# Two graph layers: layer 0 split by columns, panel 7 summed by rows, layer 1 unrolled with beta on the diagonal

## The chip, the cores and the metric

One core of a Trainium2 chip. The metric is the device time in microseconds (us), median of three runs. "The span" is from the first to the last instruction of one profiled execution.

## What is computed

```python
# layer 0, N = 4096, F = 128
A_hat = A + eye(N);  deg = sum(A_hat, axis=1);  d = where(deg > 0, rsqrt(deg), 0)
x = layernorm(x + (d[:, None] * A_hat * d[None, :]) @ x @ W.T + b)
# layer 1
scale = 1 / (sum(A, axis=1) + beta)
x = layernorm(x + scale[:, None] * (A @ x + beta[:, None] * x) @ kernel + bias)
```

A is 4096 x 4096 float32, 64 MB, so it can't be kept on chip and is read for each layer.

## The kernel before, in words

A is cut into 8 x 8 blocks of 512 x 512, 1 MB each, laid out as 128 partitions x 2048. Block (J, I) multiplies the features of row block J and adds to the output of row block I, which has a PSUM bank of its own. "Panel I" is all blocks (J, I); its sum over J gives the degrees of row block I, hence `dinv` and the scaled features y of that block. So (J, I) can be multiplied once its own transfer is there and panel J has been summed.

A block is multiplied in one of two ways. **Native**: 4 float32 matmuls of 128x128 by 128x512, seen as 8 records. **Split**: ScalarE copies half a block (128x1024) to float32r as `hi_a`, VectorE subtracts to get `lo_a`, and TensorE does 12 matmuls, hi x hi, hi x lo and lo x hi for four tiles; each buffer of `hi_a` and `lo_a` holds half a block, and there are 4 of each (`NHI`, `NLO`). Layer 1 is all split. In layer 0 all (7, I) and the (6, I) of odd I are split, 12 blocks, and 52 are native (`SPLIT`).

Layer 0 runs in stages t. Stage t loads panel t; VectorE adds its 8 blocks one by one into `part` (L553, `degree`), adds the identity to the diagonal block (L559), folds the sum in two steps (`fold`, L577 and L578), TensorE sums over partitions with `ones` (`sum_degrees`, L804), VectorE copies the result (`save_rowsum`, L582 to L587), GpSimd takes the power -0.5 (L393, L395), VectorE scales the features (`scale_features`, L595) and, for split columns, makes `hi_y` and `lo_y` (L601, L602) and adds the bias to `feat` (L607). Those last steps of panel t-1 stand in VectorE's queue at loads 1 and 2 of stage t. TensorE in stage t multiplies two blocks (J, t), then all (t-1, I), then other (J, t), and then sums the degrees of panel t, all in the order of its queue. Blocks that wait too long for their y are dropped and loaded again (`KEEP`); there are 12 slots for the whole run, 4 in memory later used for x1 and scaled features, and 3 in memory later used for results of layer 0. A planner (`place_blocks`) walks uses and loads and writes down the slot and the semaphore counts that each load waits for on SP's queue; a split block's slot is free when `lo_a` has been made.

The last output blocks of layer 0 are finished one after the other, (7, I) last in each. Behind each: ScalarE copies the bank to `agg` (`copy_out`, L442), TensorE projects with the weights (`project`, L812), VectorE adds the residual (L616), takes statistics (L627) and moments (L639), GpSimd computes `vareps`, `negmean`, `rstd` (a power) and `shift` (L401 to L408), ScalarE normalises (L449) and copies to hi (L459), VectorE makes lo (L650).

Layer 1 has 8 steps s of 8 blocks; the epilogue of step s-1 runs in pieces between the halves of step s: residual in halves 4 to 7, statistics in 8 and 9, moments in 10, normalise on ScalarE in 13 and 14. `beta * x` is made by ScalarE (`self_term`, L504, L506) and added on TensorE by an identity matmul (L846) ahead of the last block; the bias is added to a copy (`biased`, L703). Steps 2 to 7 are a loop on each engine. Panel 7's blocks are still in slots when layer 1 begins and serve step 0. All engine queues are in order.

Of the kernel before, what the change touches and what calls it, by code (L numbers as in the profile page):

```python
# [11 lines left out]
HALF = T // 2 * B  # L30
SLOTS = 12
STAGING_SLOTS = 4
RESULT_SLOTS = 3
KEEP = [4] * 5 + [3, 3, 2]
SAVE_AT, SCALE_AT = 1, 2

RESIDUAL_AT = 4
STATS_STEP = 2
PIECES = T + T // STATS_STEP + 1
SELF_AT = 6  # L40
BIAS_AT = 14
NORMALISE0_AT = (0, 6, 11)
NORMALISE_AT = 13
PROJECT_AT = 0

BEHIND = 2
BETWEEN = [0, 1, 0, 1, 1, 1, 1]
EARLY = 2
AHEAD = 2


SPLIT = {(7, I) for I in range(8)} | {(6, I) for I in (1, 3, 5, 7)}
SPLIT_Y = sorted({J for J, I in SPLIT})
NHI, NLO = 4, 4
# [3 lines left out]

FINAL = [I for I in range(LAST) if LAST - I <= KEEP[LAST]] + [I for I in range(LAST) if LAST - I > KEEP[LAST]]
STORES = 2  # L60
SPARE = 4


class Use:


    def __init__(self, J, I):
        self.J, self.I, self.native = J, I, (J, I) not in SPLIT


class Load:


    def __init__(self, J, I, degree_pos):
        self.J, self.I, self.degree_pos = J, I, degree_pos
        self.waits = {}


def layer0_uses():

    stages = []
    for t in range(LAST):
        first = list(range(min(2, t - 1))) if t > 1 else []
        late = [t - 2, t - 1] if t == LAST - 1 else []
        rest = [J for J in range(t) if J not in first + late]
        stages.append([Use(J, t) for J in first] + [Use(t - 1, I) for I in range(t - 1, -1, -1)] + [Use(J, t) for J in rest])  # L90
    t = LAST
    stages.append([Use(J, t - 1) for J in late] + [Use(t - 1, I) for I in range(t - 1, -1, -1)])
    natives = [5, 6, 0, 1, 2, 3, 4]
    behind = [Use(J, t) for J in natives[:BEHIND]]
    natives = natives[BEHIND:]

    ending = []
    for n, I in enumerate(FINAL):
        ending.append(Use(t, I))
        ending += [Use(J, t) for J in natives[:BETWEEN[n]]]  # L100
        natives = natives[BETWEEN[n]:]
    ending.append(Use(t, t))
    assert not natives
    return stages, behind, ending


def layer0_loads():

    stages = []
    for t in range(NP):  # L110
        loads = [Load(J, t, J) for J in range(t)]
        again = [Load(t - 1, I, None) for I in range(t - 1, -1, -1) if t - 1 - I > KEEP[t - 1]]
        loads = loads[:2] + again + loads[2:]
        loads += [Load(J, t, J) for J in range(t, NP)]
        stages.append(loads)
    again = [Load(LAST, I, None) for I in FINAL if LAST - I > KEEP[LAST]]
    return stages, again
# [7 lines left out]
def place_blocks():  # L125

    stages, behind, ending = layer0_uses()
    load_stages, again = layer0_loads()
    uses = [u for stage in stages for u in stage] + behind + ending
    loads = [l for st in load_stages for l in st] + again  # L130
    native = split = 0
    for n, u in enumerate(uses):
        u.position = n
        if u.native:
            u.index, native = native, native + 1
        else:
            u.index, split = split, split + 1

    reuse = [Use(J, LAST) for J in FINAL + [LAST]]
    for n, u in enumerate(reuse):  # L140
        u.native, u.index, u.position = False, split + n, len(uses) + n
    next_panel = [Load(J, LAST - 1, None) for J in range(NP)] + [Load(J, LAST - 2, None) for J in range(SPARE)]
    position_of = {(u.J, u.I): u.position for u in uses + reuse}
    staging_from = next(u.position for u in uses + reuse if not u.native) - AHEAD
    results_from = ending[0].position
    until = {}
    for n in range(SLOTS + STAGING_SLOTS + RESULT_SLOTS):
        until[n] = len(uses) + NP + 1 if n < SLOTS else staging_from if n < SLOTS + STAGING_SLOTS else results_from
    free = [(s, {}) for s in sorted(until, reverse=True)]
    held, dropped, queue = {}, [], uses + reuse  # L150
    taken = {n: 0 for n in until}
    position = 0
    staging_waits = {"native": 0, "degrees": 0}
    for n, l in enumerate(loads + next_panel):
        drops = l.degree_pos is not None and l.J - l.I > KEEP[l.J]

        last_use = next((u.position for u in stages[l.I + 1]), 0) if drops else position_of[(l.J, l.I)]
        if n >= len(loads):
            last_use = len(uses) + NP
        while True:  # L160
            fits = [f for f in free if last_use < until[f[0]]]
            if fits:
                break
            if dropped and dropped[0].degree_pos >= 1:
                d = dropped.pop(0)
                free.append((d.slot, {"degrees": degree_count(d.I, d.degree_pos)}))
                continue
            u = queue[position]
            b = held[(u.J, u.I)]
            u.load = b  # L170
            position += 1
            if u.I == LAST and u in uses:
                continue
            waits = {"native": u.index + 1} if u.native else {"split": 2 * u.index + 2}
            if u in reuse:
                waits |= {"native": before.index + 1 for before in uses if before.native and (before.J, before.I) == (u.J, u.I)}
# [3 lines left out]
            del held[(u.J, u.I)]  # L180
# [5 lines left out]
        if SLOTS <= l.slot < SLOTS + STAGING_SLOTS and l.degree_pos is not None:  # L186
            staging_waits["degrees"] = max(staging_waits["degrees"], degree_count(l.I, l.degree_pos))
        if drops:
            dropped.append(l)
        else:  # L190
            held[(l.J, l.I)] = l
    for u in queue[position:]:
        u.load = held[(u.J, u.I)]
    staging_waits["native"] = sum(u.native for u in uses[:staging_from])
    return stages, behind, ending, load_stages, again, reuse, next_panel, split, staging_waits


def two_gnn_layers(nc, x, adj, w0t, b0, w1, b1, beta, out):
    f32, f32r = mybir.dt.float32, mybir.dt.float32r
    ALU, ACT = mybir.AluOpType, mybir.ActivationFunctionType  # L200
    stages, behind, ending, load_stages, again, reuse, next_panel, splits0, staging_waits = place_blocks()

    odd = {l.J: l for l in next_panel if l.I == LAST - 1}
    even = odd | {l.J: l for l in next_panel if l.I == LAST - 2}

    ctx = ExitStack()
    with ctx:
# [5 lines left out]

        blocks = sb("blocks", [P, SLOTS, T * B])
        feat = sb("feat", [P, NP, T * F])

        others = [J for J in range(NP) if J not in SPLIT_Y]
        hi_y, lo_y = (sb(n, [P, len(SPLIT_Y), T * F], f32r) for n in ("hi_y", "lo_y"))
        with nc.sbuf_tensor("result_slots", [P, RESULT_SLOTS, T * B], f32) as result_slots:
            pass  # L220
        hi_x, lo_x = (sb(n, [P, len(others), T * F], f32r) for n in ("hi_x", "lo_x"))
        scaled = sb("scaled", [P, LAST, T * F])
        with nc.sbuf_tensor("staging_slots", [P, STAGING_SLOTS, T * B], f32) as staging_slots:
            pass
# [305 lines left out]
        def _(vec):  # L530
# [143 lines left out]
            for u in early:  # L674
                lo_use(u)
# [214 lines left out]
```

## Time and profile before

| | us |
|---|---|
| median of 3 runs | 507.15 (506.43 to 507.31) |
| profiled execution | 505.63 |
| its span | 503.8 |
| TensorE busy | 432.9 |
| VectorE busy | 387.6 |
| ScalarE busy | 203.8 |
| bytes read | 139.08 MB |

Busy times are unions over the whole span. Matmuls overlap in the pipeline, so the duration of one record is longer than the distance to the next; the text goes by distances.

### The profile page before, as it was taken

Reading aid. Unit: us, or ns where it says so; the run is one execution under the profiler, and the core shown is the slowest. Engines: PE = TensorE matmul, PEld = TensorE weight load, DVE = VectorE, ACT = ScalarE, POOL = GpSimd, SP = SyncE. Lnnn points to the kernel's source line nnn. Section 1 sums busy time; section 2 is a strip of 40 time slices with the busy share of each in tenths; the row PEclk is TensorE's granted clock in tenths of the full one; section 3 lists DMA queues with packets and bytes.
Section 4 is the critical chain, followed back from the end, with each engine's and each line's share of the span. In section 5 each row is a group of like instructions: output and inputs, shape, how many; then the busy total and the mean of one; then the engine's idle time right before and its main releaser. Section 6 shows DMA issues by size and latency. Waiting matters only on the chain.

```text
span 503.8 us, 5325 instructions
## 1 busy us (share of the span) xinstructions
PE 432.9 (86%) x1592; PEld 283.8 (56%) x1592; DVE 387.6 (77%) x517; ACT 203.8 (40%) x282; POOL 79.5 (16%) x90
## 2 busy tenths in 40 slices
PE   0036859989999999999999978999999999999992
PEld 0022424444444444465675765878787878787871
DVE  3979797969492590798977677979797979797972
ACT  1000000000000000331577768778787878787861
POOL 0020202000200200201133333030303030303031
PEclk9999697999999999999999999999999999999997
DMA  8999969396999688544744067468989888989200
GB/s 342 412 421 419 422 237 424 137 416 260 385 420 420 240 322 318 210 168 167 250 168 166 7 246 259 159 244 334 356 342 353 344 349 342 350 347 346 85 21 21
DMA packets 21762, 141.41 MB, mean 281 GB/s; under 512 B 2544, under 2 KB 2800, under 8 KB 5104
## 3 DMA queue, kind: packets, MB, share of 16 engines
q1 hardware_dynamic: 20592, 139.09, 70.3%
q10 hardware_dynamic: 1152, 2.10, 1.1%
q8 instruction: 9, 0.15, 0.1%
q14 instruction: 9, 0.07, 0.0%
HBM read 139.08 MB, written 2.10 MB: 280 GB/s over the span
## 4 chain that ended last, share of the span: by engine, by line
issue 40%; PE 22%; DVE 17%; POOL 13%; DMA 5%; ACT 1%; SPq 1%; POOLq 0%; DVEq 0%
PE bank L761 19%; DVE work L553 11%; POOL rstd L406 5%; DMA blocks<-adj_in 4%; POOL negmean L402 3%; POOL vareps L401 3%; POOL power L393 2%; PE bank L804 2%; DVE lo_a L567 2%; ACT feat L449 1%; DVE work L577 1%; DMA result_slots<-adj_in 1%; DVE scaled L595 1%; SPq L341 1%; DVE self_f L578 1%
## 5 line engine op out<-in xcount | busy, mean ns | idle before, releaser
L427 ACT ACTIVATE hi_a<-blocks 128x1024 fp32r<-128x1024 f32 x152 | 156.2, 1053 | 245.5 <-PE bank L761 204.1
L567 DVE TENSOR_TENSOR lo_a<-blocks,hi_a 128x1024 fp32r<-128x1024 f32 x152 | 180.3, 1217 | 42.1 <-ACT hi_a L427 41.1
L761 PE MATMUL bank<-blocks,scaled 128*128 128x512 f32 x272 | 124.9, 610 | 0.3 <-DVE rowsum L582 0.3
L761 PEld LDWEIGHTS bank<-blocks,scaled 128*128 128x128 f32 x272 | 52.8, 196 | 63.2 <-issue 62.3
L776 PE MATMUL bank<-hi_a,hi_x 128*128 128x512 f32 x192 | 76.0, 396 | 5.1 <-DVE lo_a L567 5.1
L553 DVE TENSOR_TENSOR work<-work,blocks 128x2048 f32<-128x2048 f32 x34 | 77.9, 2290 | 2.8 <-DMA blocks<-adj_in 0.7
L777 PE MATMUL bank<-lo_a,hi_x 128*128 128x512 f32 x192 | 74.8, 389 | 0.0
L778 PE MATMUL bank<-hi_a,lo_x 128*128 128x512 f32 x192 | 74.8, 389 | 0.0
L393 POOL TENSOR_TENSOR power<-clamped,neg_half 128x4 f32<-128x4 f32 x8 | 21.1, 2640 | 211.6 <-DVE clamped L587 211.6
L776 PE MATMUL bank<-hi_a,hi_y 128*128 128x512 f32 x112 | 47.2, 421 | 6.3 <-DVE lo_a L567 5.3
L761 PE MATMUL bank<-result_slots,scaled 128*128 128x512 f32 x88 | 42.7, 631 | 7.1 <-DVE scaled L595 5.3
L804 PE MATMUL bank<-ones,self_f 128*128 128x1 f32 x64 | 10.5, 286 | 41.7 <-DVE self_f L578 41.7
L401 POOL TENSOR_TENSOR vareps<-meanvar,eps 128x4 f32<-128x4 f32 x16 | 13.9, 867 | 204.2 <-DVE meanvar L639 204.2
L776 PEld LDWEIGHTS bank<-hi_a,hi_x 128*128 128x128 f32 x192 | 36.1, 188 | 14.2 <-DVE lo_a L567 4.4
L778 PE MATMUL bank<-hi_a,lo_y 128*128 128x512 f32 x112 | 43.8, 391 | 0.0
L777 PE MATMUL bank<-lo_a,hi_y 128*128 128x512 f32 x112 | 43.8, 391 | 0.0
L778 PEld LDWEIGHTS bank<-hi_a,lo_x 128*128 128x128 f32 x192 | 36.0, 188 | 7.6
L777 PEld LDWEIGHTS bank<-lo_a,hi_x 128*128 128x128 f32 x192 | 36.1, 188 | 7.1
L804 PEld LDWEIGHTS bank<-ones,self_f 128*128 128x128 f32 x64 | 10.4, 242 | 46.3 <-issue 29.5
L761 PEld LDWEIGHTS bank<-result_slots,scaled 128*128 128x128 f32 x88 | 17.6, 202 | 28.2 <-issue 22.2
L582 DVE COPY rowsum<-bank 128x4 f32<-128x4 f32 x8 | 1.3, 163 | 38.7 <-PE bank L804 38.7
L776 PEld LDWEIGHTS bank<-hi_a,hi_y 128*128 128x128 f32 x112 | 21.0, 188 | 16.2 <-DVE lo_a L567 9.9
(66 smaller groups left out, 375.4 us busy)
## 6 DMA issues: line engine op xcount, KB each, us to landing
blocks<-adj_in SPq DMA_DIRECT2D x109, 1024.0 KB, 6.7
result_slots<-adj_in SPq DMA_DIRECT2D x12, 1024.0 KB, 7.9
staging_slots<-adj_in SPq DMA_DIRECT2D x9, 1024.0 KB, 15.1
feat<-x_in SPq DMA_DIRECT2D x8, 256.0 KB, 15.3
out<-work ACTq DMA_DIRECT2D x8, 256.0 KB, 2.1
b_sb<-b_in SPq DMA_DIRECT2D x2, 256.0 KB, 17.7
w_sb<-w0t_in SPq DMA_DIRECT2D x1, 64.0 KB, 18.6
w_sb<-w_in SPq DMA_DIRECT2D x1, 64.0 KB, 18.1
```

What stands on the lines that cost most here:

```text
L393: nc.gpsimd.tensor_tensor(power[:, :], clamped[:, :], neg_half[:, :], ALU.pow).then_inc(pool_step, 1)
L401: nc.gpsimd.tensor_tensor(vareps[:, :], meanvar[:, :, 1], eps[:, :], ALU.add).then_inc(pool_step, 1)
L402: nc.gpsimd.tensor_tensor(negmean[:, :], zeros[:, :], meanvar[:, :, 0], ALU.subtract).then_inc(pool_step, 1)
L406: nc.gpsimd.tensor_tensor(rstd[:, :], vareps[:, :], neg_half[:, :], ALU.pow).then_inc(pool_step, 1)
L427: nc.scalar.activation(hi_a[:, buf, :], slot_of(slot)[:, h * HALF:(h + 1) * HALF], ACT.Copy).then_inc(hi_ready, 1)
L553: nc.vector.tensor_tensor(part, first, slot_of(l.slot), ALU.add).then_inc(degrees, 1)
L567: nc.vector.tensor_tensor(lo_a[:, (2 * static + h) % NLO, :], slot_of(slot)[:, h * HALF:(h + 1) * HALF], hi_part, ALU.subtract).then_inc(l ...
L761: last = nc.tensor.matmul(bank[u.I][:, :], scaled[:, u.J, k * F:(k + 1) * F], slot_of(u.load.slot)[:, k * B:(k + 1) * B], start=opens(u.I) ...
L776: nc.tensor.matmul(dst[:, :], hf, ha, start=start and h == 0 and k == 0, stop=False)
L777: nc.tensor.matmul(dst[:, :], hf, la, start=False, stop=False)
L778: last = nc.tensor.matmul(dst[:, :], lf, ha, start=False, stop=done)
L804: last = nc.tensor.matmul(bank[LAST][:, g:g + 1], fold_f[:, g * P:(g + 1) * P], ones[:, :], start=True, stop=True)
```

## The change

- Layer 0 by columns: J = 0 to 3 native (32 blocks, "whole"), J = 4 to 7 split (32 blocks).
- Slots: 12 for the whole run, and 3, 2 and 3 that end at different times, 20 in the early stages. 13 pairs in `AGAIN` are loaded for the degrees, dropped, and loaded again for their use. Layer 1 loads all its 64 blocks. A slot is free when TensorE has used its block (`half_used`), as `lo` is now written over the block itself; `hi_a` has 6 buffers.
- Only panels 0 to 6 are summed from their blocks. Panel 7's degrees come from 8 row chunks (1 MB each, from a second, row-wise layout of the last row block) which ScalarE copies in place with an accumulated sum, placed in stages 4 to 6. Stage 7 is then all split: (4,7), (5,7), (6,6) to (6,0), (6,7).
- The y of panels 0 to 3 is scaled at load 1 of the next stage, ahead of that stage's first degree add, instead of at load 2.
- One list `flow` holds the end of layer 0 and the 64 blocks of layer 1, unrolled: (7,6), (0,7), (7,5), (1,7), (7,4), (2,7), (7,3), (3,7), (7,2), (7,1), (7,0), (7,7), then eight steps with J in the order 6, 5, 4, 3, 2, 1, 0, 7. Epilogue pieces stand at fixed distances behind a finished block.
- `beta` is put on the diagonal: ScalarE scales the identity by beta into `beta_diagonal` (4 instructions a step), VectorE adds it to the diagonal block two blocks ahead. The identity matmuls, `self_f`, `beta4`, `scale4` and `biased` are gone. So is `negmean`; `shift` is computed on VectorE from `rstd`, which GpSimd gives.

The core of the diff:

```diff
-STAGING_SLOTS = 4
-RESULT_SLOTS = 3
-KEEP = [4] * 5 + [3, 3, 2]
-SPLIT = {(7, I) for I in range(8)} | {(6, I) for I in (1, 3, 5, 7)}
-NHI, NLO = 4, 4
+FROM_ROWS = 7
+STAGING_SLOTS = 3
+LATE_Y_SLOTS = 2
+EARLY_SLOTS = 3
+NHI = 6
+WHOLE = 4
+ROWS_BEHIND = 5
+DIAGONAL_AHEAD, BETA_AHEAD = 2, 6
+COPY_OUT = 2
+RESIDUAL, STATS, MOMENTS, SHIFT = 4, 5, 6, 8
+NORMALISE, SPLIT_X1 = 10, 12
+STATS1, MOMENTS1, SHIFT1, NORMALISE1, STORE1, BIAS1 = 8, 10, 12, 13, 15, 14
+AGAIN = {(4, 0), (5, 0), (5, 1)} | {(6, I) for I in range(4)} | {(7, I) for I in range(6)}
+FILLS = {6: [], 5: [0], 4: [1], 3: [2], 2: [3], 1: [], 0: [], 7: []}
+CHUNKS_IN = {4: 2, 5: 2, 6: 4}
...
+def sequence():
+    stages = []
+    for t in range(NP):
+        first = [0, 1][:max(t - 1, 0)] if t < LAST else [4, 5]
+        rest = [J for J in range(t) if J not in first] if t < LAST else [LAST - 1]
+        stages.append([Use(0, J, t) for J in first] + [Use(0, t - 1, I) for I in range(t - 1, -1, -1)] + [Use(0, J, t) for J in rest])
+    flow = []
+    for e, I in enumerate(ORDER):
+        flow += [Use(0, J, LAST) for J in FILLS[I]] + [Use(0, LAST, I)]
+        flow[-1].completes = e
+    for s in range(NP):
+        flow += [Use(1, J, s) for J in ORDER]
+        flow[-1].completes = NP + s
+    return stages, flow
...
@@ gpsimd
-                nc.gpsimd.tensor_tensor(negmean[:, :], zeros[:, :], meanvar[:, :, 0], ALU.subtract).then_inc(pool_step, 1)
-                nc.gpsimd.tensor_tensor(shift[:, :], negmean[:, :], rstd[:, :], ALU.mult).then_inc(rstd_ready, 1)
@@ scalar
+            def sum_chunk(l):
+                act.wait_ge(block_in[l.slot], l.arrived)
+                nc.scalar.activation(slot_of(l.slot), slot_of(l.slot), ACT.Copy,
+                                     accum_out=chunk_sum[:, l.I - FROM_ROWS, l.chunk % 2, l.chunk // 2:l.chunk // 2 + 1]).then_inc(chunks_done, 1)
+            def scale_diagonal(s):
+                for k in range(T):
+                    last = nc.scalar.activation(beta_diagonal[:, k * P:(k + 1) * P], ident[:, :], ACT.Copy,
+                                                scale=beta_sb[:, s * T + k:s * T + k + 1])
+                last.then_inc(beta_ready, 1)
@@ vector
+            def lo_use(u, h):
+                half = 2 * u.index + h
+                vec.wait_ge(hi_ready, half + 1)
+                here = slice(h * HALF, (h + 1) * HALF)
+                nc.vector.tensor_tensor(low_of(u.load.slot)[:, here], slot_of(u.load.slot)[:, here],
+                                        hi_a[:, half % NHI, :].bitcast(f32), ALU.subtract).then_inc(lo_ready, 1)
+            def shift_of(e):
+                vec.wait_ge(rstd_ready, e + 1)
+                nc.vector.scalar_tensor_tensor(shift[:, :], meanvar[:, :, 0], -1.0, rstd[:, :], ALU.mult, ALU.mult).then_inc(shift_ready, 1)
+                chain = [(SAVE_AT, save_rowsum), (SAVE_AT if t <= WHOLE else SCALE_AT, scale_features)] if t >= 1 else []
+            for n, u in enumerate(stages[LAST]):
+                if n == 2:
+                    save_rowsum(LAST - 1)
+                    scale_features(LAST - 1)
+                if n == 5:
+                    save_rowsum(LAST)
+                if n == 6:
+                    scale_features(LAST)
+                lo_use(u, 0)
+                lo_use(u, 1)
+            for n, u in enumerate(flow):
+                if n + DIAGONAL_AHEAD < len(flow) and flow[n + DIAGONAL_AHEAD].J == flow[n + DIAGONAL_AHEAD].I:
+                    late_diagonal(flow[n + DIAGONAL_AHEAD])
+                for h in range(2):
+                    if not u.whole:
+                        lo_use(u, h)
+                    behind(n, h)
@@ tensor
+            for n, u in enumerate(flow):
+                ...
+                if n >= 1 and flow[n - 1].completes is not None:
+                    project(flow[n - 1].completes)
```

## Rows read from the trace of the kernel before

**Rows 1.** the page's busy time by engine: us, share of the span, instructions:

```profile
PE 432.9 (86%) x1592; PEld 283.8 (56%) x1592; DVE 387.6 (77%) x517; ACT 203.8 (40%) x282; POOL 79.5 (16%) x90
```

**Rows 2.** timeline of ScalarE, copies of finished sums: start, us, what:

```profile
318.74 0.60 ACT L442 ACTIVATE work<-bank 128x512 f32<-128x512 f32 x1 [0.24 <-PE bank L778]
...
493.44 0.60 ACT L442 ACTIVATE work<-bank 128x512 f32<-128x512 f32 x1 [3.11 <-PE bank L778]
```

**Rows 3.** steady step: length, busy PE, PEld, DVE, ACT, POOL, clock, DMA:

```profile
357.36:382.35 24.99, 24.18 (x114) 19.81 (x113) 21.28 (x31) 19.51 (x27) 4.29 (x5) 1.00 0.89 347
```

**Rows 4.** waits in six steady steps: who for whom, total, times, longest:

```profile
DVE lo_a L567 <- ACT hi_a L427: 21.1, 12, 3.1
...
ACT work L449 <- POOL shift L408: 16.4, 6, 2.8
...
PE bank L776 <- DVE lo_a L567: 4.3, 6, 0.8
```

**Rows 5.** timeline of TensorE, layer 0:

```profile
131.47 0.95 PE L804 MATMUL bank<-ones,self_f 128*128 128x1 f32 x8
...
171.03 17.33 PE L761 MATMUL bank<-blocks,scaled 128*128 128x512 f32 x40
...
188.19 3.60 PE L761 MATMUL bank<-result_slots,scaled 128*128 128x512 f32 x8
...
209.69 0.59 PE L761 MATMUL bank<-result_slots,scaled 128*128 128x512 f32 x1
```

**Rows 6.** timeline of TensorE, split blocks and one wait:

```profile
240.69 0.50 PE L776 MATMUL bank<-hi_a,hi_y 128*128 128x512 f32 x1 [0.46 <-DVE lo_y L602]
...
246.28 1.05 PE L812 MATMUL bank<-w_sb,work 128*128 128x128 f32 x8
...
302.18 0.50 PE L776 MATMUL bank<-hi_a,hi_x 128*128 128x512 f32 x1 [2.89 <-DVE lo_a L567]
```

**Rows 7.** timeline of VectorE, a fold, scaling, adds and splits:

```profile
126.84 0.69 DVE L578 TENSOR_TENSOR self_f<-work 128x512 f32<-128x512 f32 x1
...
207.09 0.88 DVE L595 TENSOR_SCALAR scaled<-feat,dinv 128x128 f32<-128x128 f32 x4 [1.25 <-POOL dinv L395]
...
209.91 2.29 DVE L553 TENSOR_TENSOR work<-work,blocks 128x2048 f32<-128x2048 f32 x1
...
212.12 2.35 DVE L567 TENSOR_TENSOR lo_a<-blocks,hi_a 128x1024 fp32r<-128x1024 f32 x2
...
214.39 2.29 DVE L553 TENSOR_TENSOR work<-work,blocks 128x2048 f32<-128x2048 f32 x1
```

**Rows 8.** timeline of GpSimd, powers:

```profile
102.83 1.01 POOL L393 TENSOR_TENSOR power<-clamped,neg_half 128x4 f32<-128x4 f32 x1 [20.32 <-DVE clamped L587]
...
133.11 3.02 POOL L393 TENSOR_TENSOR power<-clamped,neg_half 128x4 f32<-128x4 f32 x1 [28.99 <-DVE clamped L587]
...
359.65 1.86 POOL L406 TENSOR_TENSOR rstd<-vareps,neg_half 128x4 f32<-128x4 f32 x1
```

**Rows 9.** timeline of VectorE, a diagonal and an epilogue's pieces:

```profile
88.97 0.69 DVE L559 TENSOR_TENSOR result_slots<-result_slots,ident 128x512 f32<-128x512 f32 x1
...
259.80 0.69 DVE L650 TENSOR_TENSOR lo_x<-feat,hi_x 128x512 fp32r<-128x512 f32 x1
...
262.46 0.38 DVE L639 BATCH_NORM_AGGREGATE meanvar<-stats 128x2 f32<-128x6 f32 x4
```

**Rows 10.** two stretches, columns as in rows 3:

```profile
48.00:51.00 3.00, 0.00 (x0) 0.00 (x0) 2.97 (x2) 0.00 (x0) 0.00 (x0) 0.53 1.00 415
...
300.00:312.00 12.00, 8.21 (x34) 6.14 (x35) 7.86 (x11) 10.22 (x17) 3.80 (x4) 1.00 0.68 262
```

**Rows 11.** timeline of TensorE, one projection and what follows:

```profile
371.01 1.05 PE L812 MATMUL bank<-w_sb,work 128*128 128x128 f32 x8
...
371.82 0.48 PE L776 MATMUL bank<-hi_a,hi_x 128*128 128x512 f32 x1
```

More of the change, by code:

```diff
@@ L76, in __init__ @@
         self.waits = {}
[L79 to L104, printed above, removed]
@@ new lines, in transfers @@
+def transfers(stages, flow):
+    use_of = {(u.J, u.I): u for u in [u for st in stages for u in st] + flow if u.layer == 0}
+    out = []
+    for t in range(FROM_ROWS):
+        row = [Load(J, t, J, None if (J, t) in AGAIN else use_of[(J, t)]) for J in range(NP)]
+        again = [Load(t - 1, I, None, use_of[(t - 1, I)]) for I in range(t - 1, -1, -1) if (t - 1, I) in AGAIN]
+        out.append(row[:2] + again + row[2:])
+    chunks = [Load(None, I, chunk=c) for I in range(FROM_ROWS, NP) for c in range(2 * T)]
+    for t, count in CHUNKS_IN.items():
+        for n in range(count):
+            out[t].insert(len(out[t]) - 2 * n, chunks.pop(0))
+    assert not chunks
+    here = {(l.J, l.I) for row in out for l in row if l.use}
+    late = [u for st in stages[FROM_ROWS:] for u in st] + flow
+    out.append([Load(u.J, u.I, None, u) for u in late if u.layer == 1 or (u.J, u.I) not in here])
+    return out
@@ L125, in place_blocks @@
 def place_blocks():
[L127 to L131, printed above, removed]
+    stages, flow = sequence()
+    load_stages = transfers(stages, flow)
+    uses = [u for st in stages for u in st] + flow
+    whole = split = 0
     for n, u in enumerate(uses):
         u.position = n
-        if u.native:
-            u.index, native = native, native + 1
+        if u.whole:
+            u.index, whole = whole, whole + 1
@@ L146, in place_blocks @@
[L146 to L159, printed above, removed]
+    loads = [l for st in load_stages for l in st]
@@ new lines, in place_blocks @@
+    for l in loads:
+        if l.use:
+            l.use.load = l
+    staging_end = next(u.position for u in uses if not u.whole) - SPLIT_AHEAD
+    late_y_end = next(u.position for u in uses if not u.whole) - LATE_Y_AHEAD
+    first_done = next(u.position for u in flow if u.completes == 0)
+    ends = [len(uses) + 1] * SLOTS + [staging_end] * STAGING_SLOTS + [late_y_end] * LATE_Y_SLOTS + [first_done] * EARLY_SLOTS
+    until = dict(enumerate(ends))
+    free = [(s, {}) for s in sorted(until, key=until.get)]
@@ L167, in place_blocks @@
                 continue
-            u = queue[position]
-            b = held[(u.J, u.I)]
-            u.load = b
+            u = uses[position]
+            b = u.load
             position += 1
[L172 to L176, printed above, removed]
+            waits = {"whole": u.index + 1} if u.whole else {"half": 2 * u.index + 2}
@@ L746, in _ @@
+            e = 2 * NP - 1
+            residual(e)
+            row_stats(e)
+            moments(e)
+            shift_of(e)
         @block.tensor
```

750 lines of the change are left out of this document (322 added, 428 removed).

## The prediction

> **What bounds the kernel now.** The engine table comes first [rows 1]: TensorE is busy 432.9 of 503.8 us, VectorE 387.6. These are averages over two different regimes, so each is read where it rules. The starts of the ScalarE copies that follow a finished sum give the layer-1 steps [rows 2]: step 0 ends at 318.7, step 7 at 493.4. Seven steps take 174.7 us, 24.96 each, and 10.4 us of tail follow. In one steady step VectorE is busy 21.28 of 24.99 us, ScalarE 19.51 [rows 3]. The waits of the six steady steps say what fills the rest [rows 4]: ScalarE waits 16.4 us in all, 2.7 a step, for `shift` from GpSimd, VectorE 21.1, or 3.5 a step, for `hi_a`, and TensorE 4.3, 0.7 a step, for `lo_a`. So layer 1 goes by one loop, moments, GpSimd, normalise, `hi_a`, `lo_a`, and not by an engine that is full.
>
> In layer 0, TensorE is fed without a gap once it has a backlog: the degree sum after stage 4 starts at 131.5, and native blocks follow with 8 matmul records each, 40 records from 171.03 to 188.19, so 3.43 us a block [rows 5]. The 42 blocks up to (5,6), positions 0 to 41, are done when the next record group starts at 209.69. A split block costs less on TensorE: two of them from 240.69 to 246.28, 2.74 with the first block's startup taken off [rows 6]. It costs VectorE more: where a degree add and a split alternate, 209.91, 212.12, 214.39, the add takes 2.21 and the two `lo_a` 2.27, together 4.48 us [rows 7].
>
> **The change, part by part.**
>
> *Twenty more split blocks.* Columns 4 to 7 make 32 split blocks instead of 12, and 32 native ones instead of 52. TensorE saves 20 x (3.43 - 2.74) = 13.8 us. VectorE gets 20 x 2.27 = 45.4 us more; it saves one panel's degrees, 7 x 2.2 to 2.4 and the fold of 1.9, 18 us. Net +27 us on VectorE. These 20 blocks lie in stages 5 to 7, among the degree adds, where no native backlog is left to cover them.
>
> *Up to stage 4.* `scale_features` moves ahead of the second load, so VectorE stands idle while GpSimd computes the power. GpSimd then takes 1.01 us instead of 3.02, as it did where VectorE waited [rows 8]. Per panel VectorE gets 0.3 to 0.8 us later and y is ready 1 to 2 us earlier. Both are covered: stage 4 ends on TensorE's own 8 natives, at 131.5 as now [rows 5].
>
> *Stage 5.* TensorE sums panel 4's degrees at 131.5, VectorE, which has stood idle since its fold (126.84 + 0.69 now [rows 7]), needs 0.6 us for the save, 3.3 for GpSimd, 2.1 for scale, hi and lo (207.09 to 209.91 less the 0.7 for the bias behind it [rows 7]), and y4 is there at 138.3. TensorE does (0,5),(1,5) until 139, then waits for the splits. VectorE from 139: 6 x 4.48 + 0.6 for the diagonal [rows 9] = 27.5, with the fold 168.5. TensorE finishes (4,0) at 163.4, then two natives and (4,5), stage end 173, degree sum 173.9. It had 6 x 2.74 + 4 x 3.43 = 30.2 us of work in 41.5.
>
> *Stage 6.* y5 at 180.1, VectorE again 27.5 us for six adds with six splits, (5,0) done on TensorE at 209.6, two natives, two splits, end 222.0 (209.6 + 6.9 + 5.5). That is 12.3 us later than the 209.7 of now.
>
> *Transfers.* There are 149 blocks instead of 130 (13 dropped and loaded again, 8 row chunks, panel 7, and nothing kept into layer 1). At 415 GB/s [rows 10] one lasts 2.53 us, so 48 us more in all. I went through the waits of each load: the first pair of panel 5 is issued at 124, that of panel 6 at 164, the last of panel 6 lands near 197 and is added at 204; after that each load trails a TensorE release by 12 uses. I cost them at nothing; their cover is the 27.5 us of VectorE in each stage. If it fails, each late block is 2.5 us.
>
> *Row chunks on ScalarE.* 8 sums of 128x2048. A `hi_a` of 128x1024 takes at most 1.2 (a step holds 16 of them in 19.51 of busy time [rows 3]), so at most 2.4 us each, 19 in all, between 120 and 205, where ScalarE has some 20 copies of splits to do. The bounds are nothing and 19 us; I take nothing, since `hi_a` runs three blocks ahead.
>
> *Stage 7 and the rest of layer 0.* Ten splits: 27.4 on TensorE, plus 0.6 for y6 and 2.5 where y7's scaling (3.3 + 2.1) stands between splits: end 253.2. Then 8 splits, 4 natives and 7 projections of 0.81 [rows 11]: 41.4, so 294.6 for TensorE alone. The epilogues now lag their block by up to six blocks, which takes away the ScalarE waits on GpSimd that cost 2.89 us at 302.18 [rows 6]. But VectorE has, per finished block, residual, stats, moments, shift and `lo_x`, about 3.1 us (259.80 to 262.46 + 0.38 [rows 9], and 0.17), beside 2.27 for the split: 5.4 for TensorE's 3.55. From (7,2) on four blocks finish in a row and their epilogues fall into step 0. By my account of both queues VectorE starts the first split of step 0 at 292.8 and ends the last at 324.2: 18.2 for eight splits, 11.3 for the pieces of epilogues 3 to 7 that are still open, 1.2 for two diagonals, 0.7 for the bias. ScalarE's row is as full, with a normalise for each of five blocks between the 16 `hi_a`. TensorE's floor for the end of step 0 is 294.6 + 21.9 + 0.8 = 317.3; I take VectorE's end and TensorE's last half block, 1.3: 325.5, against 318.7 now, 6.8 us later.
>
> *Layer 1, steps 1 to 7.* Gone: the 8 self records, of the shape of a projection's 8, 0.8 us of TensorE a step [rows 11] (TensorE's floor is 8 x 2.72 + 0.81 = 22.6); `negmean` and `shift` on GpSimd; the copies of scale and beta; the loops. New on VectorE: the diagonal, 0.6 (as [rows 9]), and `shift`, 0.17. So 21.3 + 0.8 - 0.1 = 22.0 busy. `shift_of` stands two halves (2.3 us) after the moments and holds back every `lo` behind it, so TensorE waits as well; GpSimd needs two operations until `rstd`. In the steady state `rstd` took 1.86 us, and a power of the same shape took 1.01 where VectorE was idle [rows 8]. I put 0.9 us of VectorE wait there and 0.4 for the `hi` of half 15 behind the normalise. Sum 23.3; bounds 22.6 (TensorE) and 25.0 (the loop as it is). The rows show that a GpSimd operation is stretched while VectorE streams. The Trainium skill, SBUF — State Buffer, section SBUF: two separate sides, explains it by a shared port pair that a GpSimd operation and a VectorE operation with two SBUF inputs hold in turn, each for a whole instruction; by that rule a VectorE that waits for `rstd` frees it at once, and the wait stays at about one power, as I took it.
>
> *Tail.* 10.4 less one small GpSimd operation, 10.2.
>
> **The sum.** Profiled span now: 318.7 + 174.7 + 10.4 = 503.8. After: 325.5 + 7 x 23.3 + 10.2 = 498.8, 5.0 less. The profiled execution took 505.6, the median is 507.15; I take the difference off the median: 502.2, faster by 1%.
>
> **The rivals.**
>
> *TensorE's floor everywhere.* If VectorE keeps ahead through step 0 and the wait for `rstd` is hidden: 317.5 + 7 x 22.6 + 10.2 = 485.9, that is 489. For it: six `hi_a` buffers instead of four, and `lo` written in place, without a buffer to wait for. Against: VectorE would be 97% busy.
>
> *The clock falls in stages 5 and 6 (slower).* From 48 to 51, in an idle stretch, the granted clock was 0.53, so mostly its lower level, 1.2 GHz [rows 10]; in a steady step it was 1.00, the 2.4 GHz level [rows 3], and from 300 to 312 too, with the wait of 2.89 us in it [rows 6, 10]. My account has idle stretches of 3.5 us at 139 and 3.2 at 181, and then 1.7 idle in every 4.48. At half rate a split takes 5.5, more than VectorE's 4.48, a native 6.9. With 12 splits and 4 natives in the two stages: 12 x 1.0 + 4 x 3.4 = 26 us if it stays low throughout, 526. It turns the sign when about five of the 26 us are spent, say one stage's natives low; its middle is 514. The Trainium skill, TensorE: Matmul & The Clock Gate, section Why this matters for your kernels, warns that a gap between bursts drops the array to half rate; by it both openings would start at 1.2 GHz, which alone is about 3 us, 505.
>
> *The loop of layer 1 stays.* ScalarE does four diagonal copies in one burst, 1.3 us, and if VectorE's wait for `rstd` and ScalarE's for `shift` still add up to what they are now [rows 4], a step is 25.0 and nothing comes back: 325.5 + 174.7 + 10.2 = 510.4, that is 514. For it: VectorE, in series with GpSimd, now stands where ScalarE stood. Against: one GpSimd operation of 1.1 us is out of the loop.
>
> *The extra loads bite.* Panels 5 and 6 with their repeats and chunks are 25 blocks, 63 us of transfers, for stages of 41.5 and 48 us, so nothing is short by rate; two or three late blocks at 2.5 us would give 509. I count it with the slower ones.
>
> **How the numbers follow.** Chances: my sum 0.50, TensorE's floor 0.20, the clock 0.14, the loop and the loads together 0.16. The first one's own range is 496 to 508, from a step of 22.9 to 23.8 (6 us) and a step-0 end of 322 to 329. The whole range goes from the floor to the middle of the slower cases less a few, 489 to 512. A change under 0.2%, 1 us, can't be told from none here. Faster by more: 0.44 of the first, 0.19 of the second, 0.03 of the rest, 0.66; the same 0.08; slower 0.26.
>
> **What would show it.** Stage 4's degree sum at 131 to 132; PE idle of 8 to 12 us in each of stages 5 and 6 with `lo` as its releaser; position 41 at about 222; copies after finished sums 23.3 apart; the last `lo` of step 0 near 324; ScalarE no longer waiting for GpSimd. Wrong if the clock is under 1.0 between 139 and 222, if the DMA is what VectorE's adds wait for, or if the steps are 22.6 or 25.

## The result: faster by 0.4%, 2.2 us behind the forecast

| | before | after |
|---|---|---|
| median | 507.15 us (505.54 to 507.61, 9 runs) | 504.43 us (504.06 to 506.23, 9 runs) |
| ratio after to before | | 0.9958, 95% interval 0.9943 to 0.9973 |
| profiled execution, its span | 505.6 us, 503.8 us | 504.16 us, 502.4 us |
| mean granted clock | 0.978 | 0.955 |

The forecast was 502.2 us, 1.0% faster. The direction is right and the time lies in the range, but more than half of the gain did not come. In the profiled spans the gain is 1.4 us, in the medians 2.7; the profiled execution of before lay 1.5 us under its median, that of after 0.3. Over all its executions the time of the kernel before spreads over 2 us (505.5 to 507.7, spans 503.7 to 505.9), and the profiled one is near the lower end. I use the spans to say where time went and the ratios for what a kernel is worth.

The page's busy times, for [rows 1]:

```profile
PE 420.1 (84%) x1592; PEld 293.7 (58%) x1592; DVE 421.0 (84%) x569; ACT 255.2 (51%) x329; POOL 48.8 (10%) x57
```

VectorE has 33.4 us more work. My terms were 27 in layer 0 and 8 x 0.7 in layer 1, 32.6. The copies of finished sums on ScalarE, for [rows 2]:

```profile
256.66 0.60 ACT L367 ACTIVATE work<-bank 128x512 f32<-128x512 f32 x1 [5.68 <-PE bank L707]
...
328.62 0.60 ACT L367 ACTIVATE work<-bank 128x512 f32<-128x512 f32 x1 [0.94 <-PE bank L707]
351.98 0.60 ACT L367 ACTIVATE work<-bank 128x512 f32<-128x512 f32 x1 [0.18 <-PE bank L707]
...
467.74 0.60 ACT L367 ACTIVATE work<-bank 128x512 f32<-128x512 f32 x1 [0.18 <-PE bank L707]
492.26 0.60 ACT L367 ACTIVATE work<-bank 128x512 f32<-128x512 f32 x1 [3.02 <-PE bank L707]
```

The first is layer 0's first finished block, the second the end of step 0, the third that of step 1, the last that of step 7. So the end of step 0 moved from 318.74 to 328.62, 9.9 us later; seven steps take 163.64 instead of 174.70, 11.1 less; the tail is 10.14. Together 1.4 us less. A steady step, columns as in [rows 3], and the waits of six steps, for [rows 4]:

```profile
375.37:398.71 23.34, 23.24 (x104) 18.38 (x102) 21.68 (x33) 18.82 (x25) 2.89 (x2) 1.00 0.96 367
```

```profile
ACT work L374 <- DVE shift L569: 21.3, 6, 3.9
DVE low_blocks L479 <- ACT hi_a L350: 5.5, 8, 1.1
DVE shift L569 <- POOL rstd L333: 4.5, 5, 0.9
PEld bank L705 <- DVE low_blocks L479: 4.3, 10, 0.5
```

ScalarE still waits 3.6 us a step ahead of its normalise, now for VectorE's `shift`, and this wait costs nothing: what mattered was VectorE's for `hi_a`, 0.9 a step instead of 3.5. TensorE is busy 23.24 of 23.34.

TensorE in stages 5 and 6, for [rows 5]: the degree sums of panels 4, 5 and 6, and the first split of either stage.

```profile
131.24 0.95 PE L725 MATMUL bank<-ones,fold_f 128*128 128x1 f32 x8
...
142.55 0.47 PE L705 MATMUL bank<-hi_a,hi_y 128*128 128x512 f32 x1 [3.38 <-DVE low_blocks L479]
...
173.59 0.95 PE L725 MATMUL bank<-ones,fold_f 128*128 128x1 f32 x8
...
184.90 0.77 PE L705 MATMUL bank<-hi_a,hi_y 128*128 128x512 f32 x1 [3.39 <-DVE low_blocks L479]
...
223.14 0.95 PE L725 MATMUL bank<-ones,fold_f 128*128 128x1 f32 x8
```

VectorE in step 0 and in a steady step, for [rows 7, 9]:

```profile
299.67 0.16 DVE L569 SCALAR_TENSOR_TENSOR shift<-meanvar,rstd 128x4 f32<-128x4 f32 x1
...
301.61 1.12 DVE L542 SCALAR_TENSOR_TENSOR work<-bank,dinv,feat 128x128 f32<-128x128 f32 x4 [1.30 <-ACT feat L374]
...
307.63 1.13 DVE L542 SCALAR_TENSOR_TENSOR work<-bank,dinv,feat 128x128 f32<-128x128 f32 x4 [1.30 <-ACT feat L374]
...
415.29 0.16 DVE L569 SCALAR_TENSOR_TENSOR shift<-meanvar,rstd 128x4 f32<-128x4 f32 x1 [0.90 <-POOL rstd L333]
```

The two rows of L542 are `residual`: VectorE stands until ScalarE has done a normalise (L374). No term of my sum has that wait. The row of L569 ahead of them is the `shift` that the first of these normalises needs. The clock in stages 5 and 6 and in step 0, columns as in [rows 3]:

```profile
142.00:174.00 32.00, 27.74 (x93) 19.06 (x93) 26.42 (x20) 14.28 (x14) 0.00 (x0) 0.89 0.70 270
...
185.00:223.00 38.00, 33.87 (x112) 23.63 (x113) 35.04 (x27) 24.82 (x25) 0.00 (x0) 0.88 1.00 407
...
300.00:312.00 12.00, 7.28 (x25) 4.97 (x23) 9.29 (x30) 8.21 (x14) 2.41 (x4) 0.86 0.47 171
```

### The profile page after: what moved, and what is told of

It reads as the page before. It is cut to its first block, busy times and chain, and to the rows that moved or that the text cites. A ratio compares the mean times of both kernels' runs of the same rounds, so it can differ in the third digit from the quotient of the medians.

```text
span 502.4 us, 4726 instructions
## 1 busy us (share of the span) xinstructions
PE 420.1 (84%) x1592; PEld 293.7 (58%) x1592; DVE 421.0 (84%) x569; ACT 255.2 (51%) x329; POOL 48.8 (10%) x57
## 4 chain that ended last, share of the span: by engine, by line
PE 44%; DVE 35%; issue 6%; POOL 5%; ACT 4%; DMA 4%; SPq 1%; POOLq 0%; DVEq 0%; ACTq 0%
PE bank L690 15%; DVE low_blocks L479 14%; DVE work L466 11%; PE bank L705 9%; PE bank L706 9%; PE bank L707 9%; DMA early_blocks<-adj_in 4%; POOL power L324 2%; DVE work L542 2%; ACT hi_a L350 2%; PE bank L725 2%; DVE stats L553 2%; PE bank L737 1%; POOL rstd L333 1%; ACT feat L374 1%
## 5 line engine op out<-in xcount | busy, mean ns | idle before, releaser
L479 DVE TENSOR_TENSOR low_blocks<-blocks,hi_a 128x1024 fp32r<-128x1024 f32 x176 | 208.8, 1215 | 16.2 <-ACT hi_a L350 16.0
L350 ACT ACTIVATE hi_a<-blocks 128x1024 fp32r<-128x1024 f32 x176 | 176.4, 1050 | 37.0 <-PE bank L707 35.6
L705 PE MATMUL bank<-hi_a,hi_x 128*128 128x512 f32 x256 | 103.7, 405 | 7.3 <-DVE low_blocks L479 6.8
L706 PE MATMUL bank<-low_blocks,hi_x 128*128 128x512 f32 x256 | 100.4, 392 | 0.0
L707 PE MATMUL bank<-hi_a,lo_x 128*128 128x512 f32 x256 | 100.3, 392 | 0.0
L690 PE MATMUL bank<-blocks,scaled 128*128 128x512 f32 x208 | 96.4, 616 | 0.0
L706 PEld LDWEIGHTS bank<-low_blocks,hi_x 128*128 128x128 f32 x256 | 48.5, 189 | 9.0
L706 PE MATMUL bank<-low_blocks,hi_y 128*128 128x512 f32 x96 | 39.7, 414 | 0.0
L329 POOL TENSOR_TENSOR vareps<-meanvar,eps 128x4 f32<-128x4 f32 x16 | 11.2, 699 | 222.1 <-DVE meanvar L563 222.1
L374 ACT ACTIVATE work<-work,shift,rstd 128x128 f32<-128x128 f32 x32 | 13.9, 483 | 31.8 <-DVE shift L569 31.8
L707 PEld LDWEIGHTS bank<-hi_a,lo_y 128*128 128x128 f32 x128 | 25.8, 202 | 5.9
```

What stands on the lines that cost most here:

```text
L329: nc.gpsimd.tensor_tensor(vareps[:, :], meanvar[:, :, 1], eps[:, :], ALU.add).then_inc(pool_step, 1)
L350: nc.scalar.activation(hi_a[:, half % NHI, :], slot_of(u.load.slot)[:, h * HALF:(h + 1) * HALF], ACT.Copy).then_inc(hi_ready, 1)
L374: last = nc.scalar.activation(dst[:, k * F:(k + 1) * F], z[:, e % 2, k * F:(k + 1) * F], ACT.Identity, bias=shift[:, k:k + 1], scale=rstd[ ...
L479: nc.vector.tensor_tensor(low_of(u.load.slot)[:, here], slot_of(u.load.slot)[:, here], hi_a[:, half % NHI, :].bitcast(f32), ALU.subtract). ...
L690: last = nc.tensor.matmul(bank[u.I][:, :], scaled[:, u.J, k * F:(k + 1) * F], slot_of(u.load.slot)[:, k * B:(k + 1) * B], start=opens(u.I) ...
L705: nc.tensor.matmul(dst[:, :], hf, ha, start=start and kk == 0, stop=False)
```

## The experiments

All are edits of the kernel after; each ratio is to the kernel before, in runs on the same chip. Differences to the kernel after, and between experiments, go across chips in part; there the kernel before had medians of 505.8 to 507.3. The table has what the profiles gave: the degree sums of stages 5 and 6, the end of step 0, the mean of steps 1 to 7, and the span.

| kernel | median us | ratio, 95% interval | sum 5 | sum 6 | step 0 ends | a step | span |
|---|---|---|---|---|---|---|---|
| after | 504.43 | 0.9958, 0.9943 to 0.9973 | 173.59 | 223.14 | 328.62 | 23.38 | 502.4 |
| e1 natives interleaved | 503.05 | 0.9929, 0.9908 to 0.9950 | 168.43 | 220.09 | 326.75 | 23.38 | 500.5 |
| e2 normalise earlier | 506.98 | 1.0017, 1.0005 to 1.0030 | 173.61 | 223.13 | 331.20 | 23.38 | 505.0 |
| e3 shift later | 499.51 | 0.9867, 0.9845 to 0.9889 | 173.62 | 223.18 | 328.67 | 22.71 | 497.8 |
| e4 e1, e2 and e3 | 500.03 | 0.9874, 0.9852 to 0.9897 | 168.85 | 221.89 | 331.14 | 22.71 | 500.3 |
| e5 e1, chunks cut short | 496.91 | 0.9808, 0.9777 to 0.9838 | 168.35 | 213.71 | 320.34 | 23.57 | 495.5 |
| e6 e1, chunk sums later | 496.64 | 0.9800, 0.9774 to 0.9825 | 168.54 | 213.82 | 320.42 | 23.48 | 494.9 |
| e7 third z buffer | 501.78 | 0.9902, 0.9877 to 0.9927 | 173.65 | 223.19 | 325.81 | 23.62 | 501.2 |
| e8 four hi buffers | 509.11 | 1.0046, 1.0031 to 1.0061 | 173.45 | 223.01 | 331.56 | 23.66 | 507.3 |
| e9 e3, e6 and e7 | 489.35 | 0.9651, 0.9630 to 0.9671 | 168.31 | 213.66 | 317.47 | 22.84 | 487.4 |
| e10 column 4 native | 500.25 | 0.9878, 0.9851 to 0.9905 | 166.25 | 219.42 | 324.68 | 23.38 | 498.5 |
| e11 shift on GpSimd | 514.02 | 1.0135, 1.0109 to 1.0161 | 173.43 | 222.99 | 328.29 | 24.83 | 512.4 |
| e12 e9 with column 4 native | 489.64 | 0.9680, 0.9650 to 0.9710 | 166.47 | 213.21 | 317.11 | 22.90 | 487.5 |

**e1: natives between the splits of stages 5 and 6.**

```diff
+        if WHOLE < t < LAST:
+            natives = [u for u in stages[t] if u.whole][2:]
+            order = [u for u in stages[t] if u not in natives]
+            for n, u in enumerate(natives):
+                order.insert(4 + 3 * n, u)
+            stages[t] = order
```

> The changed kernel with one edit in the order of TensorE's queue: in stages 5 and 6 the natives (2,t) and (3,t) stand between the splits (after the second and after the fourth one) instead of behind (t-1,0). Theory A, TensorE waits in stages 5 and 6 because VectorE gives a split only every 4.48 us and the natives that could fill the gaps stand behind: stage 5 ends about 4 us earlier, stage 6 about 10 us earlier (degree sum at 213 instead of 223), and about 8 us are left at the end, near 496.5. Rival B, the half clock after the idle stretches at 139 and 181 is what costs: the first split of each stage still waits, so at most 1 to 2 us. Rival C, VectorE's own queue is the bound right through and TensorE's order is irrelevant: nothing, 504.

Stage 5 came 5.2 us earlier, stage 6 gave back 2.1 of them and stage 7 another 1.2. So theory A held for stage 5 alone: stage 6 was to come 10 us earlier and came 3.1, and the time is 503, not 496.5. In stage 6 of e1, ScalarE and then VectorE:

```profile
196.53 1.92 ACT L361 ACTIVATE blocks<-blocks 128x2048 f32<-128x2048 f32 x1 [1.52 <-DMA blocks<-rows_in]
...
201.59 1.91 ACT L361 ACTIVATE blocks<-blocks 128x2048 f32<-128x2048 f32 x1 [3.04 <-DMA blocks<-rows_in]
```

```profile
204.56 2.36 DVE L485 TENSOR_TENSOR low_early<-early_blocks,hi_a 128x1024 fp32r<-128x1024 f32 x2 [5.17 <-ACT hi_a L356]
```

A chunk sum stands in ScalarE's queue ahead of a `hi_a`. ScalarE waits for the chunk's transfer, and VectorE, whose block is long there, waits 5.17 us behind it.

**e2: the normalise of layer 0 half a block earlier.**

```diff
-NORMALISE, SPLIT_X1 = 10, 12
+NORMALISE, SPLIT_X1 = 9, 11
```

> The changed kernel with layer 0's normalise one half earlier on ScalarE (NORMALISE 9) and lo_x one half earlier (SPLIT_X1 11). Theory A: the two waits of 1.30 us of VectorE's residual for ScalarE's normalise in step 0 go, step 0 ends 2 to 2.6 us earlier, about 502. Rival B: ScalarE waits longer for shift instead and hi_a comes later by as much: within 1 us of 504.4.

It is slower, step 0 ends 2.6 us later; neither theory had that. VectorE's two waits of 1.3 us for the normalise are still there, because the normalise itself waits for `shift`. And `shift` does not wait for GpSimd: in this run `rstd` is there from 297.1, and VectorE comes to `shift` only at 300.43, behind `lo`, `lo_x`, statistics and `lo` in its own queue.

```profile
296.12 1.01 POOL L333 TENSOR_TENSOR rstd<-vareps,neg_half 128x4 f32<-128x4 f32 x1
```

```profile
300.43 0.15 DVE L569 SCALAR_TENSOR_TENSOR shift<-meanvar,rstd 128x4 f32<-128x4 f32 x1
```

Earlier in ScalarE's queue the normalise only holds up the `hi_a` behind it: VectorE's waits for `hi_a` from 292 on add up to 2.5 us, in the kernel after to 0.6. An earlier `shift` on VectorE in layer 0 was not tried.

**e3: `shift` of layer 1 half a block later.**

```diff
-STATS1, MOMENTS1, SHIFT1, NORMALISE1, STORE1, BIAS1 = 8, 10, 12, 13, 15, 14
+STATS1, MOMENTS1, SHIFT1, NORMALISE1, STORE1, BIAS1 = 8, 10, 13, 14, 16, 14
```

> The changed kernel with layer 1's shift one half later on VectorE (SHIFT1 13) and normalise and store one half later on ScalarE (14 and 15, 16). Theory A, a steady step is VectorE's busy time plus its wait of 0.90 us for rstd: the wait goes, a step is 22.6 to 22.9 instead of 23.3, 3 to 5 us less at the end. Rival B, the step is closed through ScalarE, and the later normalise delays the hi_a of the last half and the next step's copy: a step stays at 23.3 or grows, 504 to 507.

The two ends of one steady step, and the waits of six, in e3:

```profile
374.03 0.60 ACT L367 ACTIVATE work<-bank 128x512 f32<-128x512 f32 x1 [0.28 <-PE bank L708]
396.69 0.60 ACT L367 ACTIVATE work<-bank 128x512 f32<-128x512 f32 x1 [0.59 <-PE bank L708]
```

```profile
ACT work L374 <- DVE shift L570: 14.9, 6, 3.2
DVE low_blocks L480 <- ACT hi_a L350: 6.6, 14, 1.8
ACT hi_a L350 <- PE bank L708: 5.6, 19, 0.4
```

No row of VectorE waiting for `rstd` is left, and a step is 22.67, TensorE's floor as I had it (22.6). One half block of distance between moments and `shift` was worth 0.7 us a step in the mean of the seven, and the last step fell from 24.52 to 22.93.

**e4: e1, e2 and e3 together.**

> All three edits together: the interleaved natives, the earlier normalise in layer 0, the later shift in layer 1. If the three costs are in different stretches and VectorE stays the bound between them, they add: 8 + 2.5 + 4, about 490. If one engine's total is the bound, the sum is smaller, 495.

Neither 490 nor 495: the time is 500.03, no better than e3 alone. The steps are e3's and stage 5 is e1's, but step 0 ends at 331.14, 4.4 us behind e1. Of this 1.8 are there at the end of stage 6, in a profiled execution that was the slowest of the five (502.05); the other 2.6 are what the earlier normalise cost in e2.

**e5 and e6: what the row chunks cost.** e5 is e1 with 64 KB of each row chunk loaded and 8 of its columns summed: panel 7's degrees leave the rest out. e6 is e1 with the full chunks, their sums two positions later in ScalarE's queue.

```diff
-ROWS_BEHIND = 5
+ROWS_BEHIND = 7
```

> The first experiment's order (natives interleaved in stages 5 and 6), with the row chunks cut down: each of the 8 transfers is 64 KB instead of 1 MB and ScalarE sums 8 columns instead of 2048, so panel 7's degrees are not the right ones (work left out). The first experiment gained its 5 us in stage 5 and lost 2 of them in stage 6, where ScalarE stood for two chunk transfers (1.5 and 3.0 us) and VectorE then 5.2 us for its hi_a. Theory A', the chunk sums stand in ScalarE's queue ahead of the copies and pass the wait on: stage 6's degree sum at 211 to 214 instead of 220, 8 us less at the end than the changed kernel. Rival, loads of panel 6 are late for another reason (slots): still 218 to 220.

> The first experiment's order with the sums of the row chunks two positions later in ScalarE's queue (ROWS_BEHIND 7 instead of 5), nothing left out. Theory A': ScalarE no longer waits for a chunk with a copy behind it, stage 6's degree sum at 213 to 216. Rival: the slots of the chunks come free later, the loads of panel 6 and stage 7 trail, and VectorE's adds wait for transfers: 218 or later.

Both end stage 6 at 213.7 to 213.8, 6.3 us before e1. So neither the 7.9 MB of transfers that e5 leaves out nor eight sums of 1.91 + 0.19 us cost anything that shows here; their place in the queue did.

**e7: a third buffer for z in layer 0**, so that `residual` waits for the normalise of three blocks before.

```diff
-                    if e >= 2:
-                        vec.wait_ge(normed, e - 1)
+                    if e >= 3:
+                        vec.wait_ge(normed, e - 2 if e < NP else e - 1)
```

> The changed kernel with three buffers for z in layer 0 instead of two, so that the residual of block e waits for normalise e-3 and not e-2. Theory: VectorE's two waits of 1.30 us for ScalarE's normalise in step 0 go, step 0 ends 2 us earlier. Rival: GpSimd's rstd also waits for the normalise before (1.00 us twice), so VectorE meets the same wait at its shift: step 0 ends within 0.7 us of 328.6.

```profile
325.81 0.60 ACT L371 ACTIVATE work<-bank 128x512 f32<-128x512 f32 x1 [0.92 <-PE bank L711]
```

Step 0 ends 2.81 us earlier, at 325.81, where I had 325.5. Of this 1.7 was given back in two later steps (23.72 and 24.24 instead of 23.39 and 22.92). In the second GpSimd is busy 3.83 us instead of 2.36 and VectorE waits 1.2 for `rstd`. This profiled execution was also the slowest of the four (span 501.2, the others 499.7 to 499.9), so most of what was given back belongs to it and not to the edit.

**e8: four `hi_a` buffers instead of six.**

```diff
-NHI = 6
+NHI = 4
```

> The changed kernel with 4 buffers of hi_a in turn instead of 6. If the gain in layer 1 needs the longer queue, a step grows from 23.3 towards 24 and the end is 5 us later; if the gain is the shorter path through GpSimd alone, a step stays within 0.2 of 23.3. In stage 6 VectorE's wait for the copies of (4,7) and (5,7) grows by about 2 us.

4.7 us slower in the medians, 4.9 in the spans. Of these 2.0 are in the seven steps (23.66 instead of 23.38) and 2.9 were there at the end of step 0, 2.3 of them at layer 0's first finished block (258.95). In its six steady steps ScalarE now waits 18.0 us, 45 times, for TensorE to give a buffer back:

```profile
ACT hi_a L350 <- PE bank L707: 18.0, 45, 1.3
```

**e9: e6, e3 and e7 together.**

> The changed kernel with the four edits that each took away a wait: natives interleaved in stages 5 and 6 and the chunk sums two positions later (9 us earlier at stage 6), three z buffers in layer 0 (2.8 us), shift one half later in layer 1 (4.6 us). If the waits lie in separate stretches they add up to 15 to 16 us: span 487, time 489 to 490. If VectorE's total (421 us busy) closes in, a part is given back: 493.

489.35 us, 3.5% under the kernel before, and the fastest run. The end of step 0 and a step of e9:

```profile
317.47 0.60 ACT L377 ACTIVATE work<-bank 128x512 f32<-128x512 f32 x1 [0.93 <-PE bank L718]
```

```profile
363.77:386.32 22.55, 22.55 (x105) 18.77 (x104) 22.39 (x33) 18.92 (x26) 2.89 (x2) 1.00 0.96 371
```

TensorE is busy in all of the 22.55 us, VectorE in 22.39; the mean of the seven steps is 22.84. These are near the milestones of my rival "TensorE's floor everywhere": 317.5 and 22.6, span 485.9; it is 487.4.

**e10: column 4 native again**, so 40 natives of 64 blocks instead of 32, six of the eight in stage 5 (with the chunk sums one position earlier, and panel 6's scaling one use earlier).

```diff
-WHOLE = 4
+WHOLE = 5
...
-ROWS_BEHIND = 5
+ROWS_BEHIND = 4
```

> The changed kernel with column 4 native too: 40 native blocks and 24 split ones (WHOLE 5, (4,7) ahead of (7,1), y6 scaled one block earlier in stage 7, chunk sums 4 positions behind). Theory A, VectorE is the bound of stages 5 and 6 and a split there costs 4.48 us against 3.43 for a native: stage 5 ends at 166 to 168 instead of 173.6, stage 6 at 216 to 218 instead of 223, and the end is 4 to 8 us earlier, 497 to 500. Rival, splitting column 4 pays by TensorE's 0.69 us a block: 3 to 6 us later, 508 to 510.

Faster than the kernel after by 4 us: stage 5 ends 7.3 us earlier, of which 3.7 are left at the end of stage 6 (219.42, where theory A had 216 to 218). A native costs TensorE more and VectorE nothing, and VectorE had set the pace there.

**e11: `shift` and `negmean` back on GpSimd.**

> The changed kernel with negmean and shift back on GpSimd, as before the change, VectorE no longer waits for rstd. Theory, the gain in layer 1 came from the shorter way through GpSimd: ScalarE waits longer for shift, a step is 24 or more, 508 to 510. Rival, the gain came from six hi_a buffers and the missing self matmuls, and VectorE's wait of 0.90 us is the dearer one: a step is 23.0 or less, 501 to 503.

A step is 24.83, as before the change. Waits of six steady steps:

```profile
ACT work L379 <- POOL shift L338: 29.0, 6, 5.2
DVE low_blocks L484 <- ACT hi_a L355: 17.5, 7, 3.5
```

The wait for `hi_a` is back at 2.9 us a step. Nothing but the two small operations differs from the kernel after, and 1.45 of the 1.58 us that a step had gained are lost, more than I had expected (514 instead of 508 to 510). So the gain of layer 1 needs this move; all that changed besides keeps only 0.13 without it, though with it six `hi_a` buffers are worth 0.28 a step (e8).

**e12: e9 with column 4 native**, chunk sums four positions behind.

> The version of e9 (interleaved natives, late row chunks, the shift at half 13, the third z buffer) with column 4 native as well, and the row chunks four positions behind instead of seven. Theory 1: e9 is still bound by VectorE from 168 to 248 us of the span, so three or four splits fewer in stages 5 to 7 give it a further part of the 4 us that e10 gave: 485 to 487, stage 6's degree sum at 210 to 212. Theory 2: with the natives interleaved TensorE has no gaps left to fill in these stages, and a native costs it 0.7 us more than a split: 488.5 to 490, stage 6's sum at 213 to 215. Theory 3: the row chunks, which stand in ScalarE's queue ahead of the hi copies again, hold stage 6 as they did in e1: 492 to 495, stage 6's sum near 219.

489.64, the same as e9 and theory 2's time. (The three or four splits named there are eight.) Stage 6's sum is at 213.21 against 213.66, the end of step 0 at 317.11 against 317.47. Stage 5 of e9 and of e12, columns as in [rows 3]:

```profile
131.00:168.00 37.00, 31.62 (x112) 19.98 (x111) 34.52 (x32) 17.74 (x18) 3.22 (x2) 1.00 0.75 292
```

```profile
131.00:168.00 37.00, 37.00 (x99) 17.37 (x99) 21.11 (x22) 4.01 (x4) 1.21 (x2) 1.00 1.01 411
```

The stage is full on TensorE in e12 and nearly was on VectorE in e9. It ends 1.8 us earlier in e12, but only 0.4 of that is left at the end of stage 6, so for the time it has stopped mattering whether column 4 is split.

## Why the prediction was wrong: one wait in step 0

The step that failed is the term "I take VectorE's end and TensorE's last half block, 1.3: 325.5". Measured is 328.62, 3.1 us more. Of the 3.6 us by which the span (502.4) misses the forecast (498.8), the steps are 0.5 and the tail nothing; the rest is this term. It divides at layer 0's first finished block: 253.2 plus a split of 2.74 gives 255.9, and its copy, at 256.66 with some 0.2 of latency, says 256.5, so 0.6 of the 3.1 was there before step 0. In step 0 VectorE then waits 2 x 1.30 us for a normalise, at 301.61 and 307.63, and 0.56 for a `hi_a`; its work was 1.3 us less than I had added up, and the copy follows the last `lo` by 1.8 us instead of 1.3. These small terms nearly cancel, and what is left is the size of the two waits. I had added up the pieces of epilogues 3 to 7 as VectorE's work and treated them as ready. They are a loop: `shift`, ScalarE's normalise, and the residual two blocks later that writes over z. With blocks finishing in a row, that residual comes due before the normalise, which ends at 301.51, 0.1 before the residual starts. e7 takes out the wait and nothing else, and step 0 ends at 325.81, 2.8 us earlier and 0.3 from my 325.5. e2 shows that ScalarE's place for the normalise wasn't the cause. The normalise starts when `shift` is there, at 299.86, and `shift` stands in VectorE's queue behind a `lo`, statistics, a `lo` and a `lo_x`: `rstd` had been ready for 3.1 us.

Point by point:
- **Natives up to stage 4** end at 131.24 (131.5 forecast). The first splits are ready at 142.55 and 184.90, with 3.4 us of idle ahead of them (forecast 3.5 and 3.2; y4 and y5 at 138.3 and 180.1 follow from them). Stage 5 ends at 173.59 instead of 173, stage 6 at 223.14 instead of 222.0, so each stage added some 0.6 us to my account. The term is "TensorE's last half block, 1.3", used in both: VectorE gives the two halves of a block 1.1 us apart and TensorE needs 1.4 for each, so in the kernel after and in the five experiments that keep its order here TensorE goes on to the natives 1.90 to 1.94 us after VectorE has gone on from the last `lo` of (5,0).
- **The extra loads and chunks at nothing:** held in the kernel after: VectorE's adds and splits take the 27.5 us a stage that I had (138.98 to 166.55 and 181.33 to 208.90) and never wait for a transfer, though ScalarE does. e5 and e6 show the same for e1's order. e1 shows the cover's limit: once the stage is shorter, a chunk late by 3.0 us costs 6.3.
- **Twenty more splits** cost what VectorE has to do, as forecast. They also were not all worth making: eight of them back as natives gave 4 us (e10). My prediction listed their cost but took the schedule around them as given.
- **The clock** fell as the rival had it, after idle stretches of 3.38 and 3.39 us, but as a mean only to 0.89 and 0.88. My own sign of being wrong, a clock under 1.0 between 139 and 222, came true (0.90) and cost nothing that can be seen. At 142.85 and 185.46 a split's records are 0.43 us apart, the 1.2 GHz level, later 0.23 again, the 2.4 GHz level; it also fell after waits of 2.22 us, at 156.70, and 2.70, at 303.92. What was lost came out of TensorE's next waits for `lo`. Six profiles show that: the kernel after, e2, e3, e7, e8 and e11 have the same order in stages 5 and 6, their mean clock from 139 to 222 lies between 0.90 and 0.96, and their sums of stages 5 and 6 lie within 0.22 us of each other. (The rival's 526 is a slip: 502.2 and 26 make 528.) The Trainium skill, TensorE: Matmul & The Clock Gate, section Why this matters for your kernels, warns of a gap between bursts; the trace agrees on the drop at both openings, and its price was small because VectorE was the slower one.
- **The loop of layer 1** came out at its size: a step 23.3 was 23.38 (23.19 for the first six, 24.52 for the last, whose sum waits 3.02 us), and the wait for `rstd` 0.90 was 0.90. Two parts cancelled, which is luck: VectorE is busy 21.68 instead of 22.0, and its wait for `hi_a` is 0.9 instead of 0.4. My bounds, 22.6 and 25.0, are e3 and e11.
- **From the sum to the median:** in eight of the nine executions of the kernel after, time and span differ by 1.8 to 1.9 us, so a span of 498.8 would have been a time of 500.6. I took the 5.0 us off the median instead, and the median of before lies 1.5 us above its profiled execution. That is why the time misses by 2.2 us and the span by 3.6: part of the miss is hidden by where I started.

What stays open is whether the last 1.5 us between e9 and the floor can be had. In e9's profile 1.0 of them is in one step of 23.63 us, in which GpSimd's addition took 3.36 us instead of 1.09 and VectorE waited 1.2 for `rstd`; of e12's six executions one had a span of 485.9, the floor as I had it.

## What to carry to other kernels

When epilogues pile up, put each buffer's reuse into the account as a wait of its own, beside the work: here two buffers were enough while a block finished every 7.1 us and not when four finished within 11.2. Work put into another engine's queue is priced by what stands behind it when its data are late, not by its own length. When VectorE sets the pace in a stretch, spread the work that needs only TensorE between its pieces before taking more of it away.

## What the runs showed of the hardware

Small GpSimd operations beside VectorE come in steps, not in a smooth stretch. In the kernel after:

```profile
80.33 1.01 POOL L324 TENSOR_TENSOR power<-clamped,neg_half 128x4 f32<-128x4 f32 x1 [23.55 <-DVE clamped L504]
...
132.88 3.02 POOL L324 TENSOR_TENSOR power<-clamped,neg_half 128x4 f32<-128x4 f32 x1 [27.07 <-DVE clamped L504]
...
388.87 1.09 POOL L329 TENSOR_TENSOR vareps<-meanvar,eps 128x4 f32<-128x4 f32 x1 [20.32 <-DVE meanvar L563]
390.10 1.80 POOL L333 TENSOR_TENSOR rstd<-vareps,neg_half 128x4 f32<-128x4 f32 x1
```

At 80.33 VectorE is idle. At 132.88 an add of 128x2048 has just begun on it (132.74, 2.29 us): the 2.01 us more are about the rest of that one instruction. In the steady step a `lo` of about 1.1 us runs, and the addition takes 1.09 instead of the 0.20 that it takes at an idle VectorE, 264.52. The Trainium skill, SBUF — State Buffer, section SBUF: two separate sides, has VectorE with two SBUF inputs hold the shared port pair for a whole instruction; these rows agree. So a GpSimd operation in a tight loop can cost its own time and the rest of the VectorE instruction that runs when it starts. In e11's steady steps the added `negmean` took 1.18 us beside the stream and `shift` 0.20 with VectorE idle, which is near the 1.45 us by which a step grew.
